# Turned sums of the one-hot product put into the next chunk, with two sets of PSUM banks

**Profiler page.** The page is one execution under the profiler, slowest core; times in us unless marked ns, Lnnn a source line. Parts: engine busy times, 40 slices in busy tenths (PEclk is TensorE's granted clock), DMA queues, the critical chain, the costliest instruction groups (busy, mean ns, idle before and its releaser), DMA issues. The chain is left out here.

```text
span 7299.2 us, 150569 instructions
## 1 busy us (share of the span) xinstructions
PE 4793.8 (66%) x58704; PEld 4070.9 (56%) x58704; DVE 5171.2 (71%) x8224; ACT 2626.3 (36%) x1616; POOL 5097.2 (70%) x4185
## 2 busy tenths in 40 slices
PE   4211111111104999889987999699979998599885
PEld 4211111111104777667776777577757776488884
DVE  7544444444414999789996999699979997666663
ACT  0111111111101555445553555355544554133331
POOL 3588888888840777667775777577757776177773
PEclk9655555555555999889997999799979998687875
DMA  6344444445431333323332333233323333033330
GB/s 254 75 73 73 73 73 73 73 73 73 59 71 40 108 117 117 104 84 118 118 112 73 119 117 117 65 118 120 120 85 101 119 119 106 21 78 78 78 77 26
DMA packets 435493, 674.91 MB, mean 92 GB/s; under 512 B 214817, under 2 KB 320189, under 8 KB 413619
## 3 DMA queue, kind: packets, MB, share of 16 engines
q0 software_dynamic: 232128, 183.26, 16.7%
q10 hardware_dynamic: 25920, 291.97, 10.0%
q1 hardware_dynamic: 177348, 198.40, 9.4%
HBM read 276.99 MB, written 396.14 MB: 92 GB/s over the span
## 5 line engine op out<-in xcount | busy, mean ns | idle before, releaser
L230 POOL DMA_INDIRECT sage_edges_got<-h_rows,all_index x2550 | 2632.7, 1032 | 1159.7 <-issue 1152.3
L280 PE MATMUL sage_edges_ps_feat<-sage_edges_hots,all_parts 125*64 125x320 bf16 x45000 | 3123.4, 300 | 141.9 <-DVE sage_edges_hots L252 141.3
L280 PEld LDWEIGHTS sage_edges_ps_feat<-sage_edges_hots,all_parts 125*64 125x64 bf16 x45000 | 2531.7, 110 | 710.8 <-DVE sage_edges_hots L252 193.0
L252 DVE TENSOR_SCALAR sage_edges_hots<-all_picked_src,all_node_id 125x1280 bf16<-125x1280 f16 x3750 | 1886.6, 566 | 132.2 <-PE sage_edges_ps_feat L280 71.0
L909 POOL DMA_INDIRECT table<-scatter_sums,scatter_to_row x810 | 1564.3, 1931 | 302.0 <-issue 179.6
L864 PE MATMUL scatter_ps_pick<-all_curv_part,scatter_turned_hot 125*128 125x25 bf16 x2430 | 70.1, 182 | 1275.3 <-DVE scatter_turned_hot L768 1275.3
L230 POOL DMA_INDIRECT last_edges_got<-h_rows,all_index x630 | 608.7, 966 | 327.4 <-issue 327.4
L864 PEld LDWEIGHTS scatter_ps_pick<-all_curv_part,scatter_turned_hot 125*128 125x128 bf16 x2430 | 67.2, 104 | 1280.9 <-DVE scatter_turned_hot L768 1280.9
L1121 ACT ACTIVATE sage_edges_both<-sage_run_max 128x1728 f32<-128x1728 f32 x150 | 498.2, 3321 | 681.8 <-DVE sage_run_max L1153 664.5
L1124 ACT ACTIVATE sage_edges_both<-sage_run_sum 128x1728 f32<-128x1728 f32 x150 | 496.1, 3307 | 495.0 <-DVE sage_run_sum L1153 495.0
L804 DVE TENSOR_TENSOR scatter_to_row<-all_src_f,scatter_diff 128x27 int32<-128x27 f32 x30 | 5.6, 187 | 861.3 <-POOLq L913 861.1
(11 more groups left out here) (313 smaller groups left out, 4885.7 us busy)
## 6 DMA issues: line engine op xcount, KB each, us to landing
scan_rows<-sage_edges_both ACTq DMA_DIRECT2D x150, 1728.0 KB
all_picked_src<-by_tile SPq DMA_DIRECT2D x180, 320.0 KB
sage_edges_got<-h_rows,all_index POOLq DMA_INDIRECT x2550
first_rows<-prep_zero SPq DMA_DIRECT2D x30, 877.5 KB
scatter_filled<-first_rows SPq DMA_DIRECT2D x30, 877.5 KB
scatter_tile_src<-by_tile SPq DMA_DIRECT2D x30, 864.0 KB, 4.5
scatter_rows<-in_edge SPq DMA_DIRECT2D x30, 864.0 KB, 6.4
sum_rows<-last_edges_both ACTq DMA_DIRECT2D x30, 864.0 KB
```

Of the source, the lines that this page charges most:

```text
L230: pool.indirect_dma_start(got[:, k, i, :], None, rows, bass.IndirectOffsetOnAxis(ap=index[:, k, i:i + 1], axis=0)).then_inc(self.gathered[ ...
L252: nc.vector.tensor_scalar(hots[:, (k * NA + a) % RING, :], tile_src[0:NB, k, PICKED - self.xt:PICKED, :].rearrange("b t e -> b (t e)"), no ...
L280: ins = nc.tensor.matmul(ps_feat[side * D:(side + 1) * D, q, 0:SPAN], parts[:, a, s, :], hots[:, (k * NA + a) % RING, at:at + SPAN], start ...
```

**Old kernel.**

- median of 3 runs: 7308.1 us (7303.14 to 7309.06)
- profiled execution: its own time, span: 7301.09 us, 7299.2 us
- busy in the span: PE 66%, VectorE 71%, ScalarE 36%, POOL 70%
- gathers of the conv layers (L230, sage), 2550: 2632.7 us busy
- one-hot blocks (L252, sage), 3750: 1886.6 us busy
- product (L280), 45000 matmuls: 3123.4 us busy
- the two scans (L1153), 150 each: 582.9 us busy each, 3886 ns of one
- ScalarE's copies out (L1121, L1124), 150 each: 3321 and 3307 ns of one

**Task.**

```python
def sage_conv(x, src, dst, n_nodes, wl, bl, wr):
    xj = x[src]
    deg = segment_sum(ones, dst)
    amax = where(deg > 0, segment_max(xj, dst), 0)
    amean = segment_sum(xj, dst) / maximum(deg, 1.0)
    return concatenate([amax, amean], -1) @ wl.T + bl + x @ wr.T
...
for i in range(1, N_LAYERS):          # N_LAYERS = 5
    h_res = h
    h = sage_conv(h, src, dst, n, conv_wl[i], conv_bl[i], conv_wr[i])
    h = silu(layer_norm(h, ln_g[i], ln_b[i]) + h_res)
```

**Patch.** The sums in PSUM get two sets of banks, taken in turn by chunk, and the turned rows of a chunk are written over its own sums instead of into a part of the tile `ps_work`. The turns of chunk i are issued in the middle of the product of chunk i + 1, after its node block 5 (six blocks), except for the last chunk of a layer, whose turns follow its own product. The product of a chunk waits until ScalarE has read the turned rows of two chunks ago; VectorE's copy of the sums also waits until the turns before it have read `feat`. The order of VectorE's work and of ScalarE's work stays.

```diff
--- before.py
+++ after.py
@@ -50,6 +50,7 @@
 assert PICKED % 2 == PICKED_LAST % PAIR == 0 and SPAN <= 512
 RING = 10
 MIDDLE = 8
+EARLY = 5
 DH = D // 2
 CENTRE = N // 2
 LAYERS = 5
@@ -206,7 +207,8 @@
             sp.sem_inc(self.used[k], 1)
         sp.sem_inc(self.hot_used, RING)
         sp.sem_inc(self.picked, 2)
-        sp.sem_inc(self.stood_read, 1)
+        sp.sem_inc(self.stood_read, 2)
+        sp.sem_inc(self.stood, 1)
 
     def load_index(self, sp, src, by_tile, index, tile_src, k, g, L):
         at = (g * 2 + k) * TC
@@ -268,31 +270,34 @@
             if a == MIDDLE and middle is not None:
                 middle()
 
-    def lift(self, pe, nc, ps_feat, hots, parts, c, k):
-
-        pe.wait_ge(self.picked, c + 2)
+    def lift(self, pe, nc, ps_feat, hots, parts, c, k, middle=None):
+
+        pe.wait_ge(self.stood_read, c + 1)
         for a in range(NA):
             pe.wait_ge(self.hot_made, c * NA + (a + 1))
             for s in range(3):
                 for q in range(2):
                     for side in range(2):
                         at = (side * 2 + q) * SPAN
-                        ins = nc.tensor.matmul(ps_feat[side * D:(side + 1) * D, q, 0:SPAN], parts[:, a, s, :],
+                        ins = nc.tensor.matmul(ps_feat[side * D:(side + 1) * D, k, q, 0:SPAN], parts[:, a, s, :],
                                                hots[:, (k * NA + a) % RING, at:at + SPAN],
                                                start=(a == 0 and s == 0), stop=(a == NA - 1 and s == 2))
             ins.then_inc(self.hot_used, 1)
-
-    def hold_lifted(self, dve, nc, ps_feat, feat, c):
+            if a == EARLY and middle is not None:
+                middle()
+
+    def hold_lifted(self, dve, nc, ps_feat, feat, c, k):
         dve.wait_ge(self.hot_used, c * NA + (NA + RING))
-        nc.vector.tensor_copy(feat[:], ps_feat[:, :, 0:SPAN]).then_inc(self.picked, 1)
-
-    def stand(self, pe, nc, feat, ps_rows, ident, c):
+        dve.wait_ge(self.stood, c + 1)
+        nc.vector.tensor_copy(feat[:], ps_feat[:, k, :, 0:SPAN]).then_inc(self.picked, 1)
+
+    def stand(self, pe, nc, feat, ps_feat, ident, c, k):
 
         pe.wait_ge(self.picked, c + 3)
-        pe.wait_ge(self.stood_read, c + 1)
+        rows = ps_feat[:, k, :, :].rearrange("p q e -> p (q e)")
         flat = feat[:].rearrange("p q e -> p (q e)")
         for j in range(HALVED):
-            ins = nc.tensor.transpose(ps_rows[:, j * P:(j + 1) * P], flat[:, j * P:(j + 1) * P], ident[:])
+            ins = nc.tensor.transpose(rows[:, j * P:(j + 1) * P], flat[:, j * P:(j + 1) * P], ident[:])
         ins.then_inc(self.stood, 1)
 
 
@@ -1070,17 +1075,17 @@
                 with ExitStack() as ctx2:
                     sb, ps = tiles(ctx2, "sage_edges")
                     hots = sb("hots", [NB, RING, source_rows.xt * P], BF16)
-                    ps_feat = ps("ps_feat", [P, 2, 512])
+                    ps_feat = ps("ps_feat", [P, 2, 2, 512])
                     feat = sb("feat", [P, 2, SPAN])
                     got = sb("got", [P, 2, source_rows.tp, D])
-                    ps_work = ps("ps_work", [P, 5 * 512])
-                    turned, ps_rows = ps_work[:, 0:D * W1], ps_work[:, D * W1:D * W1 + HALVED * P]
+                    turned = ps("ps_lines", [P, D * W1])[:]
                     mask_max = sb("mask_max", [P, D * W1], BF16)
                     mask_sum = sb("mask_sum", [P, D * W1], BF16)
                     both = sb("both", [P, TC, 2 * D])
                     in3, mm3, ms3 = (a.rearrange("p (f t) -> p f t", t=W1) for a in (turned, mask_max[:], mask_sum[:]))
                     lifted_in = in3[:, :, 1 + source_rows.tp:W1].rearrange("p f (g j) -> p f g j", g=2)
-                    lifted_out = ps_rows.rearrange("p (j g f) -> p f g j", g=2, f=D)
+                    lifted_out = [ps_feat[:, k, :, :].rearrange("p q e -> p (q e)")[:, 0:HALVED * P]
+                                  .rearrange("p (j g f) -> p f g j", g=2, f=D) for k in range(2)]
                     rows_by_part = scan_rows.rearrange("(p t) d -> p t d", t=T)
 
                     with nc.Block() as block:
@@ -1109,8 +1114,8 @@
                                                      ACT.Copy).then_inc(masks, 1)
                                 nc.scalar.activation(ms3, bc(keep[:, bass.ds(i, 1), :], [P, D, W1]),
                                                      ACT.Copy).then_inc(masks, 1)
-                                act.wait_ge(source_rows.stood, c + 1)
-                                nc.scalar.activation(lifted_in, lifted_out, ACT.Copy).then_inc(source_rows.stood_read, 1)
+                                act.wait_ge(source_rows.stood, c + 2)
+                                nc.scalar.activation(lifted_in, lifted_out[k], ACT.Copy).then_inc(source_rows.stood_read, 1)
                                 source_rows.wait_gathered(act, k, g, L)
                                 nc.scalar.activation(in3[:, :, 1:1 + source_rows.tp],
                                                      got[:, k, :, :].rearrange("p t f -> p f t"),
@@ -1145,7 +1150,7 @@
                                 c = L * NCH + i
                                 if which == 0:
                                     dve.wait_ge(masks, c * 2 + 2)
-                                    dve.wait_ge(source_rows.stood_read, c + 2)
+                                    dve.wait_ge(source_rows.stood_read, c + 3)
                                     dve.wait_ge(source_rows.used[k], L * (NCH // 2) + g + 2)
                                 out3, out, mask, keeps, joins = ((max3, run_max, mask_max, ALU.min, ALU.max),
                                                                  (sum3, run_sum, mask_sum, ALU.mult, ALU.add))[which]
@@ -1154,7 +1159,7 @@
                                 dve.wait_ge(scanned, c * 2 + (which + 1))
 
                             def add_parts(i, k, g):
-                                source_rows.hold_lifted(dve, nc, ps_feat, feat, L * NCH + i)
+                                source_rows.hold_lifted(dve, nc, ps_feat, feat, L * NCH + i, k)
 
                             def step(i, k, g, g_next):
 
@@ -1178,11 +1183,18 @@
 
                         @block.tensor
                         def _(pe):
-                            with pe.Fori(0, NCH // 2) as g:
-                                for k in range(2):
-                                    c = L * NCH + g * 2 + k
-                                    source_rows.lift(pe, nc, ps_feat, hots, parts, c, k)
-                                    source_rows.stand(pe, nc, feat, ps_rows, ident, c)
+                            def stand(i, k):
+                                source_rows.stand(pe, nc, feat, ps_feat, ident, L * NCH + i, k)
+
+                            def step(i, k):
+                                source_rows.lift(pe, nc, ps_feat, hots, parts, L * NCH + i, k, lambda: stand(i - 1, 1 - k))
+
+                            source_rows.lift(pe, nc, ps_feat, hots, parts, L * NCH, 0)
+                            with pe.Fori(0, NCH // 2 - 1) as g:
+                                step(g * 2 + 1, 1)
+                                step(g * 2 + 2, 0)
+                            step(NCH - 1, 1)
+                            stand(NCH - 1, 1)
 
                 with ExitStack() as ctx2:
                     sb, ps = tiles(ctx2, "sage_nodes")
```

**After the run.** Run time went up by 7.2%.

The change made the kernel slower: 7824.52 us (7823.17 to 7834.37) against 7308.1 us, a ratio of 1.0717 with a 95% interval of 1.0696 to 1.0738. The medians differ by 516 us. The profiled execution, one of these runs, has a span of 7832.5 us, 533 us more than before. Engines' busy times hardly moved, except that of TensorE's product, which is longer for the same 45000 matmuls.

The account below looks back on a forecast made before the run. The prediction took a loop of about 25.7 us through turns, copies and scans to bound the edge chunks, with POOL no longer binding: 7308 us plus 145 × 3.0 = 435 us gives 7743 us, predicted as 7740 us, between 7660 and 7810 us.

Parts of the forecast that it names:

- the loop: Edge stages: last six blocks, six more blocks, turns, two ScalarE copies and both scans close a loop of about 25.7 us.
- The direction: Whole kernel: the change makes it slower, chance 0.93; faster 0.04, within 0.2% 0.03.
- the removed stand: TensorE's gap before the turns goes; rival: blocks made ahead hide the later scan, 0.4 us a chunk, about 7250 us; faster 0.04.
- the term of the sum: Edge stages: the scan's head starts 3.0 us later in 29 of 30 chunks in 5 layers, 435 us.
- The clock was named: TensorE's clock, falling in the new waits, would add to the loss; no size or chance of its own given.

**Why the prediction was right in its direction and too low in its size.**

**Main cause.** The turns were moved behind six node blocks of the next chunk, and the scan, which needs the turned rows, is part of a loop: last six one-hots of a chunk, its last six node blocks, six blocks of the next chunk, turns, ScalarE's two copies, maximum scan, five one-hots, sum scan, and then the last six one-hots again. At full clock that loop takes 25.24 us, where a chunk took 22.69 us. With the turns alone put back ahead of the product, and the two sets of banks and new waits kept, the kernel took 7289.6 us, a ratio of 0.9991 (0.9981 to 1.0001) to the kernel before: the whole loss comes of where the turns stand. With the turns after four blocks the full-clock chunk was 23.60 us, 0.82 us less for each block. The loop accounts for 357 of the 533 us by which the profiled execution grew; most of the rest is TensorE's clock, which falls behind the wait that the loop makes.

**The direction and the loop held.** The prediction followed one chunk through the timeline, put the later turns and both copies in a row, and said that the later scan holds up the last one-hots, so that the delay comes back in every chunk but the last of a layer (145 times in five layers). The trace after shows that: VectorE waits 3.19 us for the copy of the gathered rows before its scan, 452.0 us in sum, and TensorE waits 624.4 us for one-hots. With ScalarE's two copies swapped the copy of 2.08 us left the loop and the full-clock chunk became 23.26 us, 2.0 us less; the kernel took 7419.6 us.

**What the removed stand is worth.** The sum of the prediction gave nothing for it, and that was nearly right. As a rival it was priced at 0.4 us a chunk, about 7250 us, with VectorE's busy time of 21.7 us a chunk as the limit. That limit would give 1.0 us a chunk, not 0.4, and it was not the limit that counted: with the turns after two blocks, where TensorE stands no more and the turns are hardly late, the kernel took 7280.3 us (ratio 0.9974, 0.9962 to 0.9986), and a chunk 22.59 us in place of 22.69 us. That is 0.1 us a chunk. The gathers hardly waited there (0.3 us in 500), and 17 of them take 22.6 us (1.327 us each, with the 0.30 us before each). TensorE's idle time moved to a wait for a one-hot, 1.52 us in the chunk read.

**The step that failed is the term of the sum: 3.0 us a chunk, 435 us.** The growth was 3.8 us a chunk (26.46 against 22.69 us on average). The term has two errors, and they partly cancel: it has the delay at full clock too long and puts the fallen clock at nothing.

- The delay at full clock is 25.24 - 22.69 = 2.55 us a chunk; the prediction had a loop of 25.7 us. Four of its pieces were too long. It took ScalarE's first copy as 0.69 us, while the second starts 0.60 us after the first (0.09 us). It took the second as 2.11 us, while it took 2.05 us (0.06 us). It added 5.08 and 4.95 us for the twelve blocks, while in a full-clock chunk after the change (group from 2766.91, turns at 2776.81) they took 9.90 us (0.13 us). And in its chunk the matmuls began 0.78 us behind the first of the last one-hots, at 2716.66 us against 2715.88 us (row below, VectorE, kernel before), while after the change it was 2818.84 - 2818.24 = 0.60 us (0.18 us). The four come to 0.46 us, which is 25.7 - 25.24. Over 140 chunks the delay is 140 x 2.55 = 357 us; the last chunks of the five layers, counted at 3.0 us each, grew by 2 us together.

```profile
2715.88 5.47 DVE L252 TENSOR_SCALAR sage_edges_hots<-all_picked_src,all_node_id 125x1280 bf16<-125x1280 f16 x11
```

- The clock was named, as something that would add to the loss, and left out of the sum without a reason. Behind TensorE's wait of 2.4 to 2.6 us for the 20th one-hot the granted clock fell to 0.50 (1.2 GHz) in most chunks, and 144 matmuls took 11.64 us in place of 9.97. These chunks, 106 of 140, took 26.85 us, 1.61 us more than the others: 106 x 1.61 = 171 us.

Together that is 357 + 171 + 2 us for the last chunks of the layers = 530 us, against the 533 us by which the span grew. The range ended at 7810 us and the time was 7824.5 us; without the clock's term it would have lain near 7308 + 359 = 7667 us, inside the range of 7660 to 7810 us. With the prediction's own 435 us and the clock's 171 us it would have been 7914 us, so that 7740 us came as near as it did by luck. A time near 7667 us is what an experiment gave: with 24 matmuls of no use put into the wait, and nothing else changed, all chunks took 25.18 us and the kernel 7661.8 us. The store and the index loads ran beside the same matmuls there, so the clock falls because of the wait, and not because of these transfers.

The Trainium skill, in TensorE: Matmul & The Clock Gate, section "HAM oscillation — how this bites in real kernels", describes a kernel whose TensorE waits in each tile, falls back to the throttled rate and so begins every next tile slow, and pays this once per tile. The trace agrees in kind, but not in every round, and with shorter waits than the 3 to 5 us shown there: behind waits of 2.4 to 2.6 us, 1.61 us in 106 of 140 chunks.

**What to carry to other kernels.**

Before work is put off to fill an engine's gap, follow who needs its result: if the reader sits in a loop that feeds the same engine, the delay comes back in every round, here 0.82 us for each block put in front once that loop was longer than the 22.6 us of the gathers. A gap on an engine that is not the pace is worth nothing, here 14 to 19 us of 7300 once the gap was removed without delay. When a change makes TensorE wait in each round, here by 2.0 to 2.6 us, put the price of a fallen clock into the sum, not only into the risks; the matmuls behind such a wait took 11.64 us where they took 9.97 us at full clock.

**What the runs showed of the hardware that was not expected.**

The clock did not follow the length of the wait alone. Timeline of TensorE, kernel after, two chunks in a row:

```profile
2740.02 11.64 PE L282 MATMUL sage_edges_ps_feat<-sage_edges_hots,all_parts 125*64 125x320 bf16 x144 [2.64 <-DVE sage_edges_hots L254]
...
2766.91 9.97 PE L282 MATMUL sage_edges_ps_feat<-sage_edges_hots,all_parts 125*64 125x320 bf16 x144 [2.63 <-DVE sage_edges_hots L254]
```

Waits of 2.64 and 2.63 us, and the clock fell behind the first only. A wait of 2.03 us was enough in the kernel with ScalarE's copies swapped, and one of 2.23 us was not in the kernel with the turns after four blocks. Slow chunks were 106 of 140 in the kernel after, 30 with the turns after four blocks, 27 with the copies swapped, and none with the wait filled, with the turns after two blocks (waits of 0.83 and 1.52 us in the chunks read), or in the kernel before. The kernel with the turns after two blocks has a few longer waits, and they show the same. Timeline of TensorE and stretches, turns after two blocks:

```profile
2393.66 6.58 PE L282 MATMUL sage_edges_ps_feat<-sage_edges_hots,all_parts 125*64 125x320 bf16 x94 [2.82 <-DVE sage_edges_hots L254]
...
3802.45 6.64 PE L282 MATMUL sage_edges_ps_feat<-sage_edges_hots,all_parts 125*64 125x320 bf16 x72 [2.21 <-DVE sage_edges_hots L254]
```

```profile
3802.50:3804.50 2.00, 2.00 (x16) 1.37 (x18) 2.00 (x5) 2.00 (x1) 1.70 (x2) 0.50 0.21 40
2393.70:2395.70 2.00, 2.00 (x30) 1.69 (x32) 2.00 (x5) 2.00 (x1) 1.70 (x2) 1.00 0.22 41
```

Behind 2.82 us the granted clock stayed at 1.00, and behind 2.21 us, in the last and shorter chunk of a layer, it was 0.50. What decides between two waits of the same length stays open; no run here was made to settle it.
